# LoRA terms of a fused FFN block on Trainium2: the shared pair folded into the weight, and high and low parts stacked in one tile

## The diff under test

The pair of shared LoRA matrices isn't carried as a third rank group any more. At unit 42 ScalarE and GpSimd round and split it, at units 43 to 46 TensorE multiplies A_shared by B_shared, one 128x512 tile for each quarter of the kernel, and VectorE adds the tile to that quarter before it is split. The gated LoRA (rank 64 for two batches in a token block) then has its high part in columns or rows 0 to 63 of a tile and its low part in 64 to 127. One matmul gives the products with both. A rank product takes 8 matmuls instead of 12, and its two halves are added on the way to SBUF; an output tile has two LoRA matmuls instead of three. The copies and subtractions for B_shared, one for each token block, are gone.

```diff
-SHARED_A_AT = UNITS - 8
+SHARED_AT = UNITS - 14
+FOLD_AT = UNITS - 13
 KERNEL_AT = (UNITS - 6, UNITS - 4, UNITS - 4, UNITS - 3)
 KERNEL_LO_AT = (UNITS - 6, UNITS - 4, UNITS - 3, UNITS - 2)
-SHARED_AT = (UNITS - 2, UNITS + 2, UNITS + 6, UNITS + 10)
...
+    if 0 <= v - FOLD_AT < PH:
+        out.append((("fold", v - FOLD_AT), "fold"))
...
-        shb_f = load[64:96, 1536:2048]
-        sha_f = att_rows[:, :, :].rearrange("p n k -> p (n k)").rearrange("p (k r) -> p k r", k=PH)
-
-
-        ar = wgu[:, 3072:6144].rearrange("p (k h t r) -> p h k t r", h=2, k=PH, t=TB)
+        sh_f = (load[0:96, 512:1024], load[0:96, 1536:2048])
+        sh_r = (abr[0:96, :], mixed[0:96, 0, 0, 0:512])
+        sums = kx[0:64, 0:TOK]
+
+
+        ar = wgu[:, 3072:5120].rearrange("p (k t r) -> p k t r", k=PH, t=TB)
...
-        br = wd[0:96, 0:4096].rearrange("p (t h c m) -> p h t c m", h=2, t=TB, c=C)
+        br = wd[:, 0:2048].rearrange("p (t c m) -> p t c m", t=TB, c=C)
...
-            sp.dma_start(sha_f.rearrange("p k r -> p (k r)"), shared[:, H:]).then_inc(shared_in, 16)
+            sp.wait_ge(conv_lo, 4)
+            for n in range(2):
+                sp.dma_start(sh_f[n], shared[:, H * n:H * (n + 1)]).then_inc(shared_in, 16)
...
+            def fold(k):
+
+                t = claim("fold", k)
+                if k == 0:
+                    pe.wait_ge(sh_lo, 2)
+                pe.matmul(t, sh_r[0][:, k * P:(k + 1) * P], sh_r[1], start=True, stop=True).then_inc(filled, 1)
...
                     is_freed(pe, "lora_a", PH - 1)
-                    pe.wait_ge(sh_lo, 1)
-                n = 0
                 for k in range(PH):
-                    for w, x in THREE:
-                        last = pe.matmul(t[0:96, :], ar[:, w, k, tb, :], lin_in[:, tb % 2, x, k, :, :].rearrange("p b o -> p (b o)"),
-                                         start=(n == 0), stop=(n == 11))
-                        n += 1
+                    for x in ((0, 1), (0, 1), (0, 1), (1, 0))[k]:
+                        rows = 64 if x else P
+                        last = pe.matmul(t[0:rows, :], ar[:, k, tb, 0:rows],
+                                         lin_in[:, tb % 2, x, k, :, :].rearrange("p b o -> p (b o)"),
+                                         start=(k == 0 and x == 0), stop=(k == PH - 1 and x == 0))
...
                 if c == 0:
+                    is_freed(pe, "lora_b", tb // 2 * 2 + 1)
+                    pe.wait_ge(ax_hi, 3 * tb + 3)
+                pe.matmul(t, br[:, tb, c, :], axr(tb)[:, 0, :], start=False, stop=False)
+                if c == 0:
                     is_freed(pe, "ax", tb)
-                    is_freed(pe, "lora_b", tb // 2 * 2 + 1)
-                    pe.wait_ge(sh_b_lo, tb + 1)
-                for n, (w, x) in enumerate(THREE):
-                    last = pe.matmul(t, br[:, w, tb, c, :], axr(tb)[:, x, :], start=False, stop=(n == 2))
-                last.then_inc(filled, 1)
+                pe.matmul(t, br[0:64, tb, c, :], axr(tb)[0:64, 1, :], start=False, stop=True).then_inc(filled, 1)
...
-                act.wait_ge(ax_pads, 2 * min(tb + 1, 2))
+                act.wait_ge(ax_pads, min(tb + 1, 2))
+                act.activation(axr(tb)[64:96, 0, 0:256], t[0:32, 0:256], ACT.Copy).then_inc(ax_hi, 1)
+                act.activation(axr(tb)[96:128, 0, 256:512], t[32:64, 256:512], ACT.Copy).then_inc(ax_hi, 1)
                 act.activation(axr(tb)[0:32, 0, 0:256], t[0:32, 0:256], ACT.Copy)
-                act.activation(axr(tb)[32:64, 0, 256:512], t[32:64, 256:512], ACT.Copy)
-                act.activation(axr(tb)[64:96, 0, :], t[64:96, :], ACT.Copy).then_inc(ax_hi, 1)
+                act.activation(axr(tb)[32:64, 0, 256:512], t[32:64, 256:512], ACT.Copy).then_inc(ax_hi, 1)
...
-                act.wait_ge(k_rest_in[k], 16)
+                is_freed(act, "fold", k)
...
-                if v == SHARED_A_AT:
-                    act.wait_ge(shared_in, 16)
-                    is_filled(act, "up", UNITS - 9, G - 1)
-                    act.activation(ar[:, 0, :, :, 64:96], sha_f.unsqueeze(2).to_broadcast([P, PH, TB, R]),
-                                   ACT.Copy).then_inc(sh_hi, 1)
-                if v in SHARED_AT:
-                    if v == SHARED_AT[0]:
-                        act.wait_ge(shared_b_in, 16)
-                        is_filled(act, "down", UNITS - 7, C - 1)
-                    act.activation(br[64:96, 0, SHARED_AT.index(v), :, :].rearrange("p c m -> p (c m)"), shb_f, ACT.Copy)\
-                       .then_inc(sh_b_hi, 1)
+                if v == SHARED_AT:
+                    act.wait_ge(shared_in, 32)
+                    is_filled(act, "up", SHARED_AT - 1, G - 1)
+                    for n in range(2):
+                        act.activation(sh_r[n], sh_f[n], ACT.Copy).then_inc(sh_hi, 1)
...
-                pool.memset(axr(tb)[0:32, :, 256:512].bitcast(F32), 0.0).then_inc(ax_pads, 1)
-                pool.wait_ge(ax_pads, 2 * tb + 1)
-                pool.memset(axr(tb)[32:64, :, 0:256].bitcast(F32), 0.0).then_inc(ax_pads, 1)
-                pool.wait_ge(ax_pads, 2 * tb + 2)
-
-            def shared_a_lo():
-                pool.wait_ge(sh_hi, 1)
-                pool.tensor_tensor(ar[:, 1, :, :, 64:96], sha_f.unsqueeze(2).to_broadcast([P, PH, TB, R]),
-                                   ar[:, 0, :, :, 64:96], ALU.subtract).then_inc(sh_lo, 1)
+                pool.memset(axr(tb).bitcast(F32), 0.0).then_inc(ax_pads, 1)
+                pool.wait_ge(ax_pads, tb + 1)
+
+            def shared_lo(n):
+
+                r = slice(32 * n + 32, 32 * n + 64)
+                pool.wait_ge(added, (SHARED_AT - LAG + 1) * POOLED)
+                pool.wait_ge(sh_hi, n + 1)
+                pool.tensor_tensor(sh_r[n][r, :], sh_f[n][r, :], sh_r[n][r, :], ALU.subtract).then_inc(sh_lo, 1)
+                pool.wait_ge(sh_lo, n + 1)
...
+            def add_fold(k):
+                dve.wait_ge(k_rest_in[k], 16)
+                is_filled(dve, "fold", k)
+                dve.tensor_tensor(k_f(k), bank("fold", k), k_f(k), ALU.add).then_inc(freed["fold"], 1)
...
-            def shared_b_lo(tb):
-                dve.wait_ge(sh_b_hi, tb + 1)
-                dve.tensor_tensor(br[64:96, 1, tb, :, :].rearrange("p c m -> p (c m)"), shb_f,
-                                  br[64:96, 0, tb, :, :].rearrange("p c m -> p (c m)"),
-                                  ALU.subtract).then_inc(sh_b_lo, 1)
-
             def lora_down_lo(tb):
-                dve.wait_ge(ax_hi, tb + 1)
                 t = bank("ax", tb)
-                for rows, cols in ((slice(0, 32), slice(0, 256)), (slice(32, 64), slice(256, 512)),
-                                   (slice(64, 96), slice(0, 512))):
-                    last = dve.tensor_tensor(axr(tb)[rows, 1, cols], t[rows, cols], axr(tb)[rows, 0, cols],
-                                             ALU.subtract)
+                if tb == 0:
+                    dve.wait_ge(k_lo, PH)
+                for h in range(2):
+                    r, low, cols = slice(32 * h, 32 * h + 32), slice(64 + 32 * h, 96 + 32 * h), slice(256 * h, 256 * h + 256)
+                    dve.wait_ge(ax_hi, 3 * tb + h + 1)
+                    dve.tensor_tensor(sums[r, cols], t[low, cols], axr(tb)[low, 0, cols], ALU.subtract).then_inc(ax_mid, 1)
+                dve.wait_ge(ax_hi, 3 * tb + 3)
+                for h in range(2):
+                    r, cols = slice(32 * h, 32 * h + 32), slice(256 * h, 256 * h + 256)
+                    dve.wait_ge(ax_mid, 2 * tb + h + 1)
+                    last = dve.tensor_tensor(axr(tb)[r, 1, cols], t[r, cols], sums[r, cols], ALU.add)
```

More of the change, by code:

```diff
@@ L155, in ffn_block_kernel @@
     place = {tile: n for n, (tile, _) in enumerate(ring)}
-    turns = {"act": 0, "dve": 0, "dve2": 0, "att": 0, "ctx": 0, "conv": 0, "ax": 0, "lin": 0}
+    turns = {"act": 0, "dve": 0, "dve2": 0, "att": 0, "ctx": 0, "conv": 0, "fold": 0, "ax": 0, "lin": 0}
     freed_at = []
@@ L272, in axr @@
         def axr(tb):
-            return hid[0:96, (UNITS - LAG - 1 + tb % 2) % HBUF, :, :]
+            return hid[:, (UNITS - LAG - 1 + tb % 2) % HBUF, :, :]
         staged = acc_f[:, 0:3 * TOK].rearrange("p (s t) -> p s t", s=3)
@@ L280, in ffn_block_kernel @@
         resid_in = [sem(f"resid_in{t}") for t in range(TB)]
-        la_in, lb_in, shared_in, shared_b_in = sem("la_in"), sem("lb_in"), sem("shared_in"), sem("shared_b_in")
+        la_in, lb_in, shared_in = sem("la_in"), sem("lb_in"), sem("shared_in")
         k_rest_in = [sem(f"k_in{k}") for k in range(PH)]
@@ L284, in ffn_block_kernel @@
         filled = sem("filled")
-        freed = {name: sem(f"freed_{name}") for name in ("act", "dve", "ctx", "dve2", "att", "conv", "ax", "lin")}
+        freed = {name: sem(f"freed_{name}") for name in ("act", "dve", "ctx", "dve2", "att", "conv", "fold", "ax", "lin")}
         memsets = sem("memsets")
@@ L310, in ffn_block_kernel @@
                                                  sem("lb_hi"), sem("ax_hi"))
```

(52 more changed lines are left out.)

## The computation

```python
# x: (64, 32, 512); first layer: conditional channel mixing, then a gated FFN
# (512 -> 1792 -> 512) with 4-bit weights; x1 = x + FFN(mix(x))
# second layer:
h = grouped_conv1d(x1, conv_w) + ctx[:, :, None] + bias_c      # 32 channels, 9 taps
y = h @ kernel + bias                                          # kernel 512 x 512
A_eff = einsum('bn,nri->bri', gate, lora_A)                    # 8 batches, rank 32
B_eff = einsum('bn,nor->bor', gate, lora_B)
Ax    = einsum('bri,bti->btr', A_eff, h)
Ax_s  = einsum('ri,bti->btr', lora_A_shared, h)                # rank 32
y += einsum('bor,btr->bto', B_eff, Ax) + einsum('or,btr->bto', lora_B_shared, Ax_s)
out = x1 + y
```

## The kernel as it stood

| | us |
|---|---|
| median of 3 runs | 457.12 (457.07 to 458.45) |
| the profiled execution's own time | 458.0 |
| its span in the profile | 456.2 |

### Profiler output for the unedited kernel

One profiled execution on the slowest core, in us unless ns is written; L12 is line 12 of the kernel. 1 busy time (PEld: TensorE's weight loads), 2 busy tenths in 40 slices (PEclk: granted clock), 3 DMA queues, 4 the chain that ended last, 5 costly groups with the idle time before them and its releaser, 6 DMA issues. The chain is left out here.

```text
span 456.2 us, 6746 instructions
## 1 busy us (share of the span) xinstructions
PE 447.9 (98%) x2006; PEld 362.6 (79%) x2006; DVE 406.4 (89%) x623; ACT 308.0 (68%) x539; POOL 342.0 (75%) x277
## 2 busy tenths in 40 slices
PE   7999999999999999999999999999999999999997
PEld 5877878878888888886788888888888777787875
DVE  3799999989999899999999899999999979787641
ACT  5567687666666776775676666797887889696310
POOL 3539999869999987998998889998998998231100
PEclk8899999999999999999999999999999999999999
DMA  8574643441000002000000140001000001111112
GB/s 300 193 238 138 223 142 102 176 181 50 1 1 0 1 2 92 2 0 2 0 0 2 34 164 0 1 1 61 33 1 2 0 1 43 50 48 46 46 63 77
DMA packets 11316, 28.73 MB, mean 63 GB/s; under 512 B 1264, under 2 KB 1648, under 8 KB 10000
## 3 DMA queue, kind: packets, MB, share of 16 engines
q1 hardware_dynamic: 11136, 28.04, 17.5%
q10 hardware_dynamic: 144, 0.26, 0.2%
HBM read 24.10 MB, written 4.19 MB: 62 GB/s over the span
## 5 line engine op out<-in xcount | busy, mean ns | idle before, releaser
L468 PE MATMUL psum<-mixed,wgu 128*128 128x512 f32 x896 | 247.5, 394 | 0.3 <-DVE wd L1048 0.2
L978 DVE SCALAR_TENSOR_TENSOR acc<-psum,kc,acc 128x512 f32<-128x512 f32 x336 | 233.8, 742 | 2.1 <-ACT acc L649 1.2
L468 PEld LDWEIGHTS psum<-mixed,wgu 128*128 128x128 f32 x896 | 166.4, 188 | 40.0 <-DVE resid L989 2.3
L887 POOL TENSOR_TENSOR resid<-resid,part 128x512 f32<-128x512 f32 x112 | 145.7, 1300 | 2.3 <-ACT part L661 1.9
L480 PE MATMUL psum<-hid,wd 128*128 128x512 f32 x448 | 137.1, 391 | 0.0
L649 ACT ACTIVATE acc<-psum,kc 128x512 f32<-128x512 f32 x112 | 76.4, 683 | 60.4 <-PE psum L468 45.0
L869 POOL TENSOR_TENSOR acc<-acc 128x512 f32<-128x512 f32 x56 | 74.7, 1334 | 40.2 <-ACT acc L641 38.6
L480 PEld LDWEIGHTS psum<-hid,wd 128*128 128x128 f32 x448 | 83.9, 188 | 19.0 <-DVE acc L978 1.0
L989 DVE SCALAR_TENSOR_TENSOR resid<-psum,kc,resid 128x512 f32<-128x512 f32 x112 | 82.7, 741 | 0.0
L661 ACT ACTIVATE part<-psum,kc 128x512 f32<-128x512 f32 x112 | 75.9, 679 | 0.1
L875 POOL TENSOR_TENSOR hid<-acc,hid 128x512 fp32r<-128x512 f32 x56 | 73.1, 1306 | 1.5 <-ACT hid L654 1.5
(11 more groups left out here) (114 smaller groups left out, 378.5 us busy)
## 6 DMA issues: line engine op xcount, KB each, us to landing
load<-codes SPq DMA_DIRECT2D x22, 256.0 KB, 3.3
resid<-codes SPq DMA_DIRECT2D x20, 256.0 KB, 3.1
load<-x_rows SPq DMA_DIRECT2D x4, 1024.0 KB, 6.1
resid<-x_phase SPq DMA_DIRECT2D x4, 1024.0 KB, 6.0
out<-acc SPq DMA_DIRECT2D x16, 256.0 KB, 2.0
load<-lora_a SPq DMA_DIRECT2D x1, 1024.0 KB, 4.8
load<-lora_b SPq DMA_DIRECT2D x1, 1024.0 KB, 5.1
kx<-k_raw SPq DMA_DIRECT2D x3, 256.0 KB, 5.8
```

What stands on the lines that cost most here:

```text
L468: last = pe.matmul(t, wgu_v[:, it, kind, g, :], mixed_v[:, tb % 2, half, g, :], start=(half == 0), stop=(half == 1))
L887: pool.tensor_tensor(r, r, part[:, n % 3, :].rearrange("p (b o) -> p b o", b=BB), ALU.add).then_inc(added, 1)
L978: dve.scalar_tensor_tensor(a, bank(name, u, g), sgu[:, u % IT, kind, g:g + 1], a, ALU.mult, ALU.add).then_inc(freed["dve"], 1)
```

## A guess before measuring

The prediction took VectorE as the limit up to about 370 us and TensorE from 378 us. From 457.1 us it took off 6.5 and 0.3 and added 2.8 and 0.2, giving 453.3 us, range 451.3 to 455.6.

## Measured

The kernel now needs 0.64% more time.

The changed kernel takes 460.29 us (median of 5 runs, 459.53 to 460.97) against 457.12 us for the kernel before. The ratio is 1.0064, with a 95% interval of 1.0049 to 1.0080: slower by 3 us, where the prediction said faster by 4. The profiled execution took 460.34 us.

A forecast was written before the change was run, and what follows sets the result against it.

The forecast's parts named there:

- VectorE is the limit up to 370 us, TensorE behind: Whole kernel: VectorE never idle up to about 370 us; TensorE sets the time from 378 us, 53.78 of 54 us busy.
- A rank product of 8 matmuls instead of 12 saves 0.92 us: Last stage: 0.92 us off each rank product, counted for three of four, since the first waited for ScalarE.
- Two LoRA matmuls instead of three save 0.23 us for each of 16 output tiles, 3.7 us: Last stage, output tiles: three LoRA matmuls priced at 0.69 us, so one fewer saves 0.23 us per tile, 3.7 us.
- A shorter wait before the first LoRA matmul, 0.3 us: Last stage, splitting the last rank product: wait shorter by an estimated 0.5 us, half given back, 0.3 us in the sum.
- Four adds on VectorE cost 2.8 us in full: Before 370 us: four new 128x512 adds from PSUM, 0.7 us each with gap, every one counted in full, 2.8 us.
- GpSimd's two subtractions cost 0.2 us by holding the first fold: Unit 42: two subtractions, at most 1.35 us each, replace one at unit 48 and may delay the first fold 0.2 us.
- The way to the other side: Subtractions hold first fold and bank ring, VectorE starves, longer first rank product delays last stage: some 459 us; slower had chance 0.07.

## Afterwards

### Why the prediction was wrong

The change made the kernel slower, 460.3 us against 457.1, because two side effects, on top of the 2.3 us that its new fold matmuls and their adds cost, ate more than its fewer matmuls gave. The second LoRA matmul of each output tile, cut to 64 of 128 rows, lost the overlap of its weight load and of the next one: with the same matmul on all 128 rows the kernel took 456.6 us, against 457.7 us for the kernel before on the same chip. And two new GpSimd subtractions, which split the shared pair, put GpSimd in VectorE's way while VectorE was the limit: without them the changed kernel was 2.1 us faster, and these two alone, added to the kernel before, raised it from 457.7 to 461.1 us.

- **VectorE is the limit up to 370 us, TensorE behind.** Right. The windows after show VectorE at 14.89 and 14.81 of 15 us up to 370 us, and TensorE at 49.00 of 49 us from 385 to 434 us.
- **A rank product of 8 matmuls instead of 12 saves 0.92 us.** Right in its mechanism, a little too high: 2.77 us became 2.04 us. It became 1.84 us once the LoRA matmul just ahead of it had 128 rows.
- **Two LoRA matmuls instead of three save 0.23 us for each of 16 output tiles, 3.7 us.** This step failed, and it is the larger error. It priced a matmul at 0.23 us whatever its rows, though the traced ones had 96 and 128. The one on 64 rows took 0.43 us and the group behind it 0.19 us more, so that an output tile with the convolution matmuls beside it went from 4.55 us to 4.71 instead of to 4.32. With 128 rows it was 4.31 us. By the Trainium skill, page "TensorEngine Tiling (Array Packing)", section "Key Properties", a change of tiling mode drains TensorE; the 64-row matmuls fit that, with some 0.2 us on the way in and again on the way out, but what shows the cause is the run with 128 rows, and no run here shows a drain as such. Not every gain comes back with full rows: the kernel gained 4.3 us of the 6.4 that 16 times 0.40 us would give. Most of what is missing lies at two rank products, which then waited for VectorE's last transposed part, 0.55 and 0.49 us.
- **A shorter wait before the first LoRA matmul, 0.3 us.** Right in kind, too small: at the last token block the wait of TensorE there went from 0.30 us to none, the one ahead of that block's rank product from 0.25 us to none, and the one at the first token block from 0.57 to 0.32 us.
- **Four adds on VectorE cost 2.8 us in full.** Right in kind, a little too high: without folds and adds the changed kernel was 2.3 us faster. They start 0.60 us apart from what follows, not 0.7. The whole stretch from the gate selection to the first output tile grew by only 1.8 us. In it the change also took out a subtraction of B_shared on VectorE (1.27 us) and four matmuls of the first rank product, for which the prediction counted nothing; which of them gave the remaining 0.6 us isn't shown.
- **GpSimd's two subtractions cost 0.2 us by holding the first fold.** This step failed too. It looked at what waits for them by a semaphore, and the first fold matmul waited for nothing. What counted was the stretch behind them, where VectorE multiplies tiles in SBUF for the gate selection. Before, VectorE began 40 ns ahead of GpSimd and the selection took 1.33 us; with GpSimd late it took 4.23 us. Without the subtractions it took 1.34 us, with the folds and adds still in. The price is that of a meeting, not of the subtractions: moved one unit later they still cost 2.0 us at the selection.
- **The way to the other side: the subtractions hold the first fold and the ring of banks, VectorE starves, 459 us.** The number came near the measured one by luck. The subtractions were the right instructions to fear, but VectorE never starved: it was busy for 10.00 of every 10 us from 275 to 315 us, and part of that was time in which its products waited for GpSimd.

The forecast of 453.3 us misses by 7.0 us. By the trace, the last stage, from the first output tile on, accounts for 5.2 us of that (1.6 us gained, 6.8 forecast) and the selection for 2.7 (2.9 lost, 0.2 forecast), less 1.0 for the stretch between them (1.8 lost, 2.8 forecast).

### What to carry to other kernels

A matmul's price is that of its shape in its stream: before cutting rows to save work, look whether the weight loads of it and its neighbour still overlap, and fill with zero rows if they don't (here 128 rows instead of 64 made the kernel 4.3 us faster). And when work is added to GpSimd, look in the trace at which VectorE instructions with two SBUF inputs it will then run beside. The gate selection was cheap where VectorE reached it ahead of GpSimd, by 40 ns in the kernel before; that this order alone decides was not tested by itself.

### What the runs showed of the hardware

- A matmul on 64 rows in a stream of 128-row ones cost 0.40 us more (0.20 on it, 0.19 to 0.20 on the next group). Matmuls on 96 rows cost nothing more, 0.69 us for three in the kernel before, as much as three on 128 rows. Nor did 64 instead of 128 columns of weights on 128 rows, mixed within one rank product: 1.84 us for 8 once the matmul ahead had 128 rows.
- VectorE's products of SBUF tiles (128x512, f32) took 0.69 us with GpSimd held back, and 1.76 to 1.80 us each where GpSimd's instructions of 1.3 us (128x512, reading SBUF) took turns with them. Adds that read one input from PSUM (the adds of the folds) stayed at 0.65 to 0.68 us beside a busy GpSimd.
